# A new prologue for a two-layer transformer kernel on eight cores

## What was changed

- x is loaded in four pieces, each with its own semaphore, and the statistics of a tile wait for its piece alone.
- For layer norm and for the norms of q and k, ScalarE takes a square root (with eps as bias); VectorE takes its reciprocal and one Newton step in place of a seed and three. A throwaway exponential follows the last root on ScalarE.
- Transposes of the normalized input go by pairs of tiles, each pair copied by one ScalarE instruction.
- The q, k, v bias is added by a one-row matmul (row of ones times bias) into the same PSUM bank; ScalarE then copies q, k, v out. The output bias goes the same way, where GpSimd had added it to the residual.
- Rotation runs over pairs of tiles in one instruction, its sum is on VectorE, and k is scaled ahead of q in each tile. The sum of the router biases moves into the prologue.
- TensorE runs dummy matmuls into bank 7: nine before the transposes and five behind each of five waits.
- In layer 1's attention three lists of four semaphores become single counting semaphores.

```diff
     def a_sync(sp):
-        sp.dma_start(xres[:], x.rearrange("(t p) d -> p t d", p=P)).then_inc(x_loaded, 16)
+        for t in range(NT):
+            sp.dma_start(xres[:, t, :], x[t * P:(t + 1) * P, :]).then_inc(x_loaded[t], 16)
         sp.dma_start(w_in[:], a_wqkv).then_inc(a_w_loaded, 16)
-        sp.dma_start(a_b_in[:], to_all(a_bqkv)).then_inc(a_b_loaded, 16)
+        sp.dma_start(a_b_in[:], a_bqkv).then_inc(a_b_loaded, 16)
         sp.dma_start(rope_in[:], a_rope).then_inc(a_rope_loaded, 16)
         sp.dma_start(scales[:], to_all(a_scales)).then_inc(a_rope_loaded, 16)
+        sp.dma_start(rbias[:, 0, :], to_all(b_br)).then_inc(rbias_loaded, 16)
+        sp.dma_start(rbias[:, 1, :], to_all(b_rb)).then_inc(rbias_loaded, 16)
         sp.dma_start(wo_in[:], a_wo).then_inc(a_wo_loaded, 16)
-        sp.dma_start(bo_in[:], to_all(a_bo)).then_inc(a_wo_loaded, 16)
+        sp.dma_start(bo_in[:], a_bo).then_inc(a_wo_loaded, 16)
...
     def a_pool(pool):
         chain = Chain(pool, consts_made)
         make_identity(pool, chain, ident_h[:])
+        pool.memset(eps[:, 0:1], LN_EPS).then_inc(eps_set, 1)
+        pool.memset(eps[:, 1:2], RMS_EPS).then_inc(eps_set, 1)
         chain.done()
         pool.sem_inc(ident_h_made, 1)
-        chain.step(pool.memset(q_pad[:].rearrange("p a b c d -> p (a b c d)"), 0.0))
+        pool.memset(q_pad[:].rearrange("p a b c d -> p (a b c d)"), 0.0).then_inc(q_cleared, 1)
+        chain.step(pool.memset(ones16[:], 1.0))
         chain.step(pool.memset(k_pad[:].rearrange("p a b c -> p (a b c)"), 0.0))
         chain.step(pool.memset(kT[:].rearrange("p a b -> p (a b)"), 0.0))
         chain.done()
...
         pool.memset(b16[:, QK0:QKV0].rearrange("p (g d) -> p g d", d=VW0)[:, :, HD0:VW0], 1.0).then_inc(b16_ready, 1)
         pool.wait_ge(rope_tables_made, 1)
-        for t in range(NT):
-            pool.wait_ge(qkv_ready, t + 1)
+        for p, pair in enumerate(PAIRS):
+            pool.wait_ge(qkv_ready, 2 * p + 2)
             for j, (c0, nh) in enumerate(((0, H0), (D, G0))):
-                src = qkv[:, t, c0:c0 + nh * HD0].rearrange("p (h d) -> p h d", d=HD0)
-                r = rb[:, t, c0:c0 + nh * HD0].rearrange("p (h d) -> p h d", d=HD0)
+                src = qkv[:, pair, c0:c0 + nh * HD0].rearrange("p t (h d) -> p t h d", d=HD0)
+                r = rb[:, pair, c0:c0 + nh * HD0].rearrange("p t (h d) -> p t h d", d=HD0)
                 for to, frm in ((slice(0, HALF0), slice(HALF0, HD0)), (slice(HALF0, HD0), slice(0, HALF0))):
-                    pool.tensor_tensor(r[:, :, to], src[:, :, frm],
-                                       tab_s[:, t, j, to].unsqueeze(1).to_broadcast([P, nh, HALF0]),
+                    pool.tensor_tensor(r[:, :, :, to], src[:, :, :, frm],
+                                       tab_s[:, pair, j, to].unsqueeze(2).to_broadcast([P, 2, nh, HALF0]),
                                        ALU.mult).then_inc(crossed_ready, 1)
-        for t in range(NT):
-            pool.wait_ge(crossed_ready, 4 * (t + 1))
-            pool.wait_ge(straight_ready, 2 * (t + 1))
-            pool.tensor_tensor(ra[:, t, :], ra[:, t, :], rb[:, t, :], ALU.add).then_inc(rot_ready, 1)
         make_identity(pool, chain, ident_b[:])
         make_causal(pool, chain, causal[:])
         make_identity(pool, chain, ident[:])
...
+        pool.wait_ge(a_wo_loaded, 32)
+        pool.tensor_copy(bo16[:], bo_in[:]).then_inc(bo16_ready, 1)
         pool.wait_ge(qk_ready, 2 * NT)
-        pool.wait_ge(a_wo_loaded, 32)
-        chain.step(pool.tensor_copy(bo16[:], bo_in[:]))
-        chain.done()
-        pool.wait_ge(a_xn_ready, NT)
-        pool.tensor_tensor(xres[:], xres[:], bo16[:].unsqueeze(1).to_broadcast([P, NT, D]),
-                           ALU.add).then_inc(a_res_ready, 1)
...
     def a_scalar(act):
+        act.wait_ge(eps_set, 2)
+        act.wait_ge(a_mv_ready, NT)
+        act.activation(ln_std[:], ln["mv"][:, :, 1], ACT.Sqrt, bias=eps[:, 0:1]).then_inc(a_std_ready, 1)
         act.wait_ge(a_w_loaded, 16)
         act.activation(w16[:], w_in[:], ACT.Copy).then_inc(w16_ready, 1)
-        for c in range(NC):
-            act.wait_ge(a_xT_ps, c + 1)
-            act.activation(a_xT[:, c, :], a_ps_t[c][:, 0:S], ACT.Copy).then_inc(a_xT_ready, 1)
+        for p in range(2):
+            act.wait_ge(a_xT_ps, p + 1)
+            act.activation(a_xT[:, :, p * 2 * P:(p + 1) * 2 * P], a_ps_xT[p], ACT.Copy).then_inc(a_xT_ready, 1)
+        for t in range(NT):
+            act.wait_ge(qkv_ps, t + 1)
+            act.activation(qkv[:, t, :], a_ps_qkv[t][:, 0:QKV0], ACT.Copy).then_inc(qkv_ready, 1)
         for t in range(NT):
             act.wait_ge(qkv_ready, t + 1)
             act.activation(sq[:, t, :], qkv[:, t, 0:QK0], ACT.Square).then_inc(sq_ready, 1)
+        act.wait_ge(ms_ready, 2)
+        act.activation(rs_std[:], ms[:], ACT.Sqrt, scale=1.0 / HD0, bias=eps[:, 1:2]).then_inc(rs_std_ready, 1)
+        act.activation(exp_first[:], eps[:, 0:1], ACT.Exp)
         act.wait_ge(a_wo_loaded, 32)
         act.activation(wo16[:], wo_in[:], ACT.Copy).then_inc(wo16_ready, 1)
         b_high_gate_up(act)
...
+    def a_layernorm(dve, chain):
+        rstd, var, steps = ln["rstd"][:], ln["var"][:], ln["sq"][:]
+        for t in range(NT):
+            dve.wait_ge(x_loaded[t], 16)
+            chain.step(dve.bn_stats(ln["stats"][:, t, :], xres[:, t, :]))
+        chain.done()
+        for t in range(NT):
+            dve.bn_aggr(ln["mv"][:, t, :], ln["stats"][:, t, :]).then_inc(a_mv_ready, 1)
+        dve.wait_ge(a_mv_ready, NT)
+        chain.step(dve.tensor_scalar(var, ln["mv"][:, :, 1], LN_EPS, None, ALU.add))
+        dve.wait_ge(a_std_ready, 1)
+        chain.step(dve.reciprocal(rstd, ln_std[:]))
+        chain.done()
+        rsqrt_newton(dve, chain, rstd, var, steps)
+        for t in range(NT):
+            dve.tensor_scalar(a_xn[:, t, :], xres[:, t, :], ln["mv"][:, t, 0:1], ln["rstd"][:, t:t + 1],
+                              ALU.subtract, ALU.mult).then_inc(a_xn_ready, 1)
     def a_vector(dve, chain):
-        dve.wait_ge(x_loaded, 16)
-        layernorm(dve, chain, xres, ln, a_xn, a_xn_ready, range(NT))
-
+        a_layernorm(dve, chain)
         dve.wait_ge(a_rope_loaded, 32)
         for j in range(2):
...
                                                     op0=ALU.mult, op1=ALU.mult))
         chain.done()
         dve.sem_inc(rope_tables_made, 1)
-
-        dve.wait_ge(b16_ready, 1)
-        for t in range(NT):
-            dve.wait_ge(qkv_ps, t + 1)
-            dve.tensor_tensor(qkv[:, t, :], a_ps_qkv[t][:, 0:QKV0], b16[:], ALU.add).then_inc(qkv_ready, 1)
-        for t in range(NT):
-            dve.wait_ge(qkv_ready, t + 1)
+        dve.wait_ge(rbias_loaded, 32)
+        chain.step(dve.tensor_tensor(rbias[:, 0, :], rbias[:, 0, :], rbias[:, 1, :], ALU.add))
+        for p, pair in enumerate(PAIRS):
+            dve.wait_ge(qkv_ready, 2 * p + 2)
             for j, (c0, nh) in enumerate(((0, H0), (D, G0))):
-                src = qkv[:, t, c0:c0 + nh * HD0].rearrange("p (h d) -> p h d", d=HD0)
-                a = ra[:, t, c0:c0 + nh * HD0].rearrange("p (h d) -> p h d", d=HD0)
-                dve.tensor_tensor(a, src, tab_c[:, t, j, :].unsqueeze(1).to_broadcast([P, nh, HD0]),
+                src = qkv[:, pair, c0:c0 + nh * HD0].rearrange("p t (h d) -> p t h d", d=HD0)
+                a = ra[:, pair, c0:c0 + nh * HD0].rearrange("p t (h d) -> p t h d", d=HD0)
+                dve.tensor_tensor(a, src, tab_c[:, pair, j, :].unsqueeze(2).to_broadcast([P, 2, nh, HD0]),
                                   ALU.mult).then_inc(straight_ready, 1)
-        dve.wait_ge(sq_ready, NT)
-        chain.step(dve.tensor_reduce(ms[:], sq[:].rearrange("p t (h d) -> p (t h) d", d=HD0), AX.X, ALU.add))
-        chain.done()
+        heads = H0 + G0
+        for p, pair in enumerate(PAIRS):
+            dve.wait_ge(sq_ready, 2 * p + 2)
+            dve.tensor_reduce(ms[:, 2 * p * heads:2 * (p + 1) * heads],
+                              sq[:, pair, :].rearrange("p t (h d) -> p (t h) d", d=HD0), AX.X, ALU.add).then_inc(ms_ready, 1)
+        def rotated(p):
+            dve.wait_ge(crossed_ready, 4 * (p + 1))
+            dve.wait_ge(straight_ready, 2 * (p + 1))
+            dve.tensor_tensor(ra[:, PAIRS[p], :], ra[:, PAIRS[p], :], rb[:, PAIRS[p], :], ALU.add).then_inc(rot_ready, 1)
+        rotated(0)
+        dve.wait_ge(rs_std_ready, 1)
+        chain.step(dve.reciprocal(rs[:], rs_std[:]))
         chain.step(dve.tensor_scalar(ms[:], ms[:], 1.0 / HD0, RMS_EPS, ALU.mult, ALU.add))
         chain.done()
-
-        rsqrt_seed(dve, chain, rs[:], ms[:], rs_sq[:])
-        for _ in range(3):
-            rsqrt_newton(dve, chain, rs[:], ms[:], rs_sq[:])
+        rsqrt_newton(dve, chain, rs[:], ms[:], rs_sq[:])
+        rotated(1)
         dve.wait_ge(pads_cleared, 1)
+        dve.wait_ge(q_cleared, 1)
         for t in range(NT):
-            dve.wait_ge(rot_ready, t + 1)
```

(107 more changed lines are left out.)

10 lines of the change are left out of this document (4 added, 6 removed).

## The program it belongs to

```python
x = x + L0_attn(layernorm(x))          # 16 heads of 16, 4 key groups, float16
# inside L0_attn:
q = (xh @ wq + bq); k = (xh @ wk + bk); v = (xh @ wv + bv)
q = rmsnorm(q, q_norm_scale); k = rmsnorm(k, k_norm_scale)   # x * rsqrt(mean(x*x) + eps) * scale, by head
q = apply_rope(q, cos, sin) * head_scale; k = apply_rope(k, cos, sin)
probs = softmax(causal(q @ k.T * head_scale))
out = (probs @ v) @ wo + bo
x = x + L0_ffn(layernorm(x)); x = x + L1_attn(layernorm(x)); x = x + L1_ffn(layernorm(x))
```

## The kernel as it stood

| what | value |
|---|---|
| time, median of 3 runs | 391.47 us (391.18 to 391.88) |
| profiled execution: span of the slowest core | 389.3 us |
| spans of the eight cores in it | 385.8 to 389.3 us |
| PE / DVE / ACT / POOL busy | 333.6 / 320.0 / 219.0 / 160.7 us |
| x issued to landed | 0.81 to 6.43 us |
| q, k, v product | 13.98 to 16.73 us |
| first scores of attention | 31.30 us |
| DMA share, 16.7 to 34 us | 0.99 to 1.00, 338 to 340 GB/s |
| granted TensorE clock, 0 to 58 us on this core | 1.00 of 2.4 GHz |

### Its profile

How to read it: one execution, slowest core, us unless ns; L and a number is a source line. 1 busy time by engine, 2 the same in 40 slices (tenths; PEclk the granted TensorE clock), 3 DMA queues, 4 the chain that set the end, 5 groups by cost and what they waited for, 6 DMA issues and landing times.

```text
span 389.3 us, 6974 instructions; the slowest of 8 cores (385.8 to 389.3 us)
## 1 busy us (share of the span) xinstructions
PE 333.6 (86%) x2310; PEld 277.9 (71%) x2310; DVE 320.0 (82%) x806; ACT 219.0 (56%) x474; POOL 160.7 (41%) x149
## 2 busy tenths in 40 slices
PE   0408876899988999886799999999999999988996
PEld 0106544778788999755688888888888888775885
DVE  3797986676766836988989999999999999957786
ACT  2426887678526333354456766666677557662752
POOL 5379504025503200334525455554444525440444
PEclk9999996899999999998899999999999999999999
DMA  5799300000000000055425122332331222000001
GB/s 156 283 330 324 83 2 1 2 2 0 3 2 1 2 0 2 2 169 157 103 88 158 32 54 56 109 85 78 95 79 47 54 56 55 1 3 1 0 2 54
DMA packets 12115, 26.55 MB, mean 68 GB/s; under 512 B 2472, under 2 KB 3888, under 8 KB 11952
## 3 DMA queue, kind: packets, MB, share of 16 engines
q1 hardware_dynamic: 12080, 26.11, 22.8%
HBM read 17.71 MB, written 0.52 MB: 47 GB/s over the span
## 4 chain that ended last, share of the span: by engine, by line
PE 62%; DVE 25%; ACT 5%; issue 5%; DMA 1%; DVEq 0%; ACTq 0%
PE bank L1522 9%; PE bank L1590 8%; PE bank L1620 8%; PE bank L1561 6%; PE bank L1640 6%; PE bank L1607 5%; PE bank L1113 4%; DVE a_nmax L678 3%; PE bank L1959 3%; PE bank L1938 3%; PE bank L1141 3%; DVE c_probs L1456 2%; DMA xres<-x 1%; ACT a_pT L693 1%; DVE b_hid L969 1%
## 5 line engine op out<-in xcount | busy, mean ns | idle before, releaser
L1312 POOL TENSOR_TENSOR c_turn<-c_raw,cosT 128x512 f32<-128x512 f32 (+2 forms) x34 | 42.3, 1244 | 94.7 <-ACT c_raw L1343 92.7
L1270 POOL TENSOR_TENSOR c_w_lo<-c_w_raw,c_high 128x512 fp32r<-128x512 f32 x32 | 47.2, 1482 | 22.7 <-ACT c_high L1264 22.7
L1456 DVE TENSOR_SCALAR c_probs<-c_probs,c_rsum 128x128 f32<-128x128 f32 (+1 forms) x64 | 51.0, 819 | 0.0
L1343 ACT ACTIVATE c_raw<-bank,c_bias 128x512 f32<-128x512 f32 (+2 forms) x34 | 22.5, 663 | 43.5 <-PE bank L1522 43.5
L1620 PE MATMUL bank<-c_pT,c_v 128*128 128x512 f32 (+2 forms) x192 | 45.0, 346 | 0.2 <-DVE c_zT L1467 0.2
L1590 PE MATMUL bank<-c_qkT 128*128 128x128 f32 (+3 forms) x128 | 43.5, 448 | 2.0 <-DVE c_qkT L1431 1.5
L1522 PE MATMUL bank<-c_xT,c_high 128*128 128x512 f32 (+2 forms) x144 | 42.0, 376 | 0.4 <-issue 0.4
L607 ACT ACTIVATE a_probs<-bank,a_nmax 128x128 f16<-128x128 f32 (+1 forms) x64 | 32.0, 527 | 14.9 <-DVE a_nmax L678 13.4
L1360 ACT ACTIVATE c_probs<-bank,c_nmax 128x128 f32<-128x128 f32 (+1 forms) x64 | 33.5, 528 | 11.9 <-DVE c_nmax L1444 10.4
L1113 PE MATMUL bank<-b_gu_hi,b_xT 128*128 128x352 f32 x128 | 36.3, 342 | 2.1 <-DVE b_hid L969 1.8
L1607 PE MATMUL bank<-ident,c_probs 128*128 128x128 f32 x160 | 28.9, 280 | 6.0 <-DVE c_probs L1456 5.1
(11 more groups left out here) (239 smaller groups left out, 897.3 us busy)
## 6 DMA issues: line engine op xcount, KB each, us to landing
c_cross<-c_raw SPq DMA_DIRECT2D x60, 128.0 KB, 2.3
c_w_raw<-in_c SPq DMA_DIRECT2D x1, 4096.0 KB, 29.8
c_w_raw<-in_c SPq DMA_DIRECT2D x4, 1024.0 KB, 5.6
b_gu_raw<-in_b SPq DMA_DIRECT2D x2, 1408.0 KB, 12.3
b_dn_raw<-in_b SPq DMA_DIRECT2D x1, 1664.0 KB, 18.3
d_up_raw<-in_d SPq DMA_DIRECT2D x4, 256.0 KB, 2.9
d_dn_raw<-in_d SPq DMA_DIRECT2D x4, 256.0 KB, 2.8
xres<-x SPq DMA_DIRECT2D x1, 512.0 KB, 5.6
```

What stands on the lines that cost most here:

```text
L1270: pool.tensor_tensor(head_low(h)[:, cols], head_raw(h)[:, cols], head_high(h)[:, cols].bitcast(F32), ALU.subtract).then_inc(w_lo, 1)
L1312: pool.tensor_tensor(turn[:, j, cols], raw[:, h % 2, j, cols], cosT[:, cols], ALU.mult).then_inc((first_cos if first else qk_cos)[j], 1)
L1456: dve.tensor_scalar(pr, pr, c_rsum[:, h % 2, i:i + 1], None, ALU.mult).then_inc(c_probs_ready[i], 1)
```

## On the chip

The kernel now needs 1.4% less time.

The changed kernel takes 385.86 us (median of 4 runs, 385.84 to 386.7) against 391.49 us for the kernel before (median of 4, 391.18 to 391.88): the ratio is 0.9857, with a 95% interval of 0.9837 to 0.9878, 5.6 us less. In the profiled execution the slowest core spans 384.1 us, before it was 389.3.

A forecast was written before the change was run, and what follows sets the result against it. Up to the first scores no engine was taken as throughput-bound: a prologue chain mostly through VectorE set the time. Savings on it, less 0.5 us for ScalarE, came to 7.6 us, giving 383.9 us, range 380.8 to 387.5.

The forecast's parts named there:

- Roots of the q and k norms: Prologue, end of sums to first scaling, 5.05 us: ScalarE root with one Newton step 2.2, rotation sum adds 0.7; 2.1 saved.
- Layer norm: Prologue, statistics to normalized rows: 3.15 us becomes 1.9, and statistics following x's pieces hide about 1 us; 2.3 us saved.
- The product: Prologue: pairwise transposes start it earlier, and its eight matmuls (2.75 us) run faster behind the dummies; 1.5 us saved.
- Squares, straight products and sums: Prologue, behind the product: these gain about 1 us, since ScalarE empties PSUM.
- Router bias: Its sum, 1.34 us between the copies of q and the first maximum, moves out of the way; 1.2 us saved.
- Dummies cost nothing where they fill waits: TensorE's dummy matmuls were claimed to cost nothing where they fill waits.
- ScalarE late for the copies of k: Prologue: ScalarE splits weights only behind roots and exponential's table load, may delay copies of k; 0.5 us against.
- The clock as the way to a loss: A dip to 0.50 where TensorE is busy, some 17 us, loses 8.5 us, ending about 392.4; slower by over 0.2%: 0.03.
- The semaphores of layer 1 change nothing: Layer 1's attention: the changed semaphores were claimed to have no effect.

## Review

### Why the prediction was right, and where it was not

The prediction was 383.9 us with a range of 380.8 to 387.5; the kernel took 385.86, from 391.49. The time fell, and lies inside the range. The main cause of the measured outcome is that VectorE's chain in the prologue became 5.8 us shorter (25.42 to 19.61 us from the end of the statistics to the first maximum, medians; 5.7 to 6.6 us on each core), and attention and what follows moved forward with it. Undone one at a time, the roots of ScalarE give back 1.8 us of it, the moved sum of the router biases 1.6, the dummies 0.7, and the middle of the prologue (q, k, v copied out by ScalarE with the bias from TensorE, rotation by pairs) 0.4 by the first scaling, together 4.5 of 5.8. (The run that undid the middle lost another 0.6 us behind the first scaling, where it changes nothing, because the granted clock of TensorE had fallen to 0.50 there on five of eight cores.) The 0.4 is what squares, sums and rotation gain, less what the one-row bias matmuls cost. Most of the remaining 1.3 us fits the transposes by pairs, which no run undid: in the run with them and without the one-row matmuls, 4.57 us pass from the first normalized row to the end of the product, in the kernel before 5.78. k scaled ahead of q brings at most 0.1 us: from the first scaling to the first transpose of q pass 2.34 us after the change and 2.44 before. Later in the program 1.2 us of the gain was lost again to the output bias.

Point by point:

- **Roots of the q and k norms** (2.1 us saved from the end of the sums to the first scaling, net of the rotation sum). It was 2.10 (5.09 to 2.99). With the roots put back on VectorE that stretch took 4.98 us and the kernel 0.9914 of the time before instead of 0.9857.
- **Layer norm** (root stretch 3.15 to 1.9 us, and 1 us of the statistics hidden, 2.3 saved). This step failed in its first half. The stretch fell by only 0.13 us (3.06 to 2.93), because ScalarE loads its table of square roots for 1.28 us when the last statistics arrive, and VectorE waits 1.50 us. With the table loaded at the start the stretch took 1.79 us. I had priced the root and not the load ahead of it. The statistics ended 0.86 us earlier on the median core and 1.66 on the latest (8.13 to 6.47); with one load put back they ended as late as 9.09.
- **The product** (starts earlier, runs faster behind the dummies, 1.5 us saved). This step failed as a whole: from the first normalized row to the end of the product pass 5.93 us, before 5.78. The pairwise transposes would have started it 1.1 us earlier, but the four one-row bias matmuls, for which the sum had no term, stood in its way. Issued ahead of the transposes they let it start 1.2 us earlier, and the first maximum came 1.23 us earlier. And it was no faster: 2.77 against 2.75 us for eight matmuls, 0.32 us from one to the next.
- **Squares, straight products and sums** (1 us). It was 1.57 from the end of the product to the end of the sums (5.12 to 3.55). With this part undone the same stretch took 5.09 us again.
- **Router bias** (1.2 us). Put back, it made the first maximum 1.56 us later; it took 1.53 us for 8 numbers because a GpSimd instruction held it, where it takes 0.17 us in the prologue of the changed kernel.
- **Dummies cost nothing where they fill waits.** In the chain that held, but they helped behind the product and not in it: without them the 16 transposes of q take 1.89 us instead of 1.07, and the first maximum comes 0.66 us later.
- **ScalarE late for the copies of k** (0.5 us against). It was late and it cost nothing: on core 0 the last transpose of k ends at 24.11 us, ScalarE is still splitting weights and starts the copies at 24.63, and the first scores at 25.71 wait for VectorE's copy of q. From the first scaling to the first maximum 2.16 us were saved in all, where I had put 1.2 less 0.5.
- **Output bias.** The sum had no term for it. Each half's output takes 1.07 us on TensorE instead of 0.47, on the path. With GpSimd adding that bias again it takes 0.47, and the work behind the two halves gains 1.2 us. The kernel's ratio was 0.982 (0.9783 to 0.9856) instead of 0.9857 (0.9837 to 0.9878), which overlap.
- **The clock as the way to a loss.** It did not happen on the whole: the mean granted clock of the cores is 0.960 to 0.982 before and after. On three cores it took a part of the gain, as said below.
- **The semaphores of layer 1 change nothing.** It held: with as much time at 0.50, layer 1 takes 247.2 to 247.8 us with them and 247.3 to 247.4 without, as told below.

In the sum the forecast had 7.6 us. To the first maximum it was 6.7 (0.86 + 5.81), with the misses in layer norm and product partly made up by the middle and the end; less the output bias the last experts of layer 0 were 5.8 us early (medians), and the kernel's time fell by 5.6. That these two agree so well is in part luck, and so is the closeness of the forecast: two steps missed by about 1.1 and 1.6 us and others were larger than forecast. In the profiled pair the cores end only 3.4 to 6.3 us earlier (median 4.3), and the slowest cores 5.2 (389.3 to 384.1).

The rest goes in the first heads of layer 1, on three cores. Each core has stretches there in which the granted clock is 0.50, the level of 1.2 GHz. By core, the time at 0.50 from the start of layer 1 to the end, and the length of that stretch (from ScalarE's first copy for layer 1 to the last instruction), in us:

```
core                          0      1      2      3      4      5      6      7
before, at 0.50             6.8   13.6    3.4    3.4    6.8    6.8   10.2    3.4
before, length            249.7  249.6  247.4  247.3  248.2  249.8  249.8  247.3
after, at 0.50              7.1    6.8    6.8    6.8    6.8    6.8    6.9   13.7
after, length             250.5  249.8  249.7  250.0  248.6  249.7  249.8  249.8
```

The three cores that had 3.4 us at 0.50 before (2, 3 and 7) have 6.8 or more after, and they alone take 2.3 to 2.7 us longer; the other five change by 0.8 us or less. The windows of core 3, first before and then after, with the granted clock as the third number from the end:

```profile
168.00:215.00 47.00, 42.95 (x251) 35.18 (x250) 43.78 (x87) 28.35 (x68) 22.67 (x17) 0.96 0.47 138
```

```profile
162.00:211.00 49.00, 43.84 (x249) 36.16 (x248) 44.32 (x87) 28.09 (x68) 21.69 (x17) 0.93 0.45 131
```

The change does not force the longer form. In the kernel with the output bias back on GpSimd, whose layer 1 is that of the changed kernel, four cores had 3.4 us at 0.50 and took 247.2 to 247.8 us, the other four 6.8 and 248.4 to 249.8. The first four also bear out that the changed semaphores of layer 1 change nothing: before, the same stretch with 3.4 us at 0.50 took 247.3 to 247.4 us. What decides how often a core falls to 0.50 was not tried.

### What to carry to other kernels

A square root on ScalarE is cheap only when its table is already in place: give ScalarE a throwaway of the same function while it waits for the load of x, or the first real one carries 1.28 us. A bias as a one-row matmul is not free where TensorE is on the path (1.2 us in the prologue and 1.2 us in the two outputs here); put it into a wait, as ahead of the transposes, or leave it to an idle engine. Keep small VectorE sums of two SBUF tensors out of stretches in which GpSimd runs long instructions, and in a prologue look at the slowest core's load, not the median's.

### What the runs showed of the hardware

- One-row matmuls between full ones cost more than their columns. In the changed kernel's output the two pairs of 256-column matmuls and two one-row ones take 1.07 us, four full ones alone 0.47, so each one-row matmul adds 0.30 us where a full one adds 0.12 (0.47 / 4). In a row they are no dearer than full ones: in the prologue four of 388 columns start 0.30 to 0.33 us apart, and the full ones behind them too. The Trainium skill, in "TensorEngine Tiling (Array Packing)", section "Key Properties", says that a change of the tiling mode drains TensorE. No run here shows whether a one-row matmul is such a change.
- The granted clock in the records does not tell TensorE's rate in the prologue. The window of the changed kernel around the product reads 1.00, the level of 2.4 GHz (core 0):

```profile
11.50:16.70 5.20, 3.90 (x13) 1.36 (x12) 2.36 (x5) 3.18 (x8) 1.98 (x3) 1.00 1.01 359
```

and yet the product's 388 columns take 0.32 us, 1.2 columns per ns, the level of 1.2 GHz. On core 3 the record reads 0.50 over the product, and its matmuls start 0.32 us apart just the same:

```profile
11.50:14.10 2.60, 2.60 (x8) 0.92 (x7) 0.90 (x4) 1.48 (x3) 0.56 (x1) 0.50 1.01 389
```

The dummies of the same width on core 0, from 16.63 us on, start 0.16 to 0.18 us apart:

```profile
16.63 1.81 PE L762 MATMUL bank<-a_w,ident_h 128*128 128x388 f16 x10 [1.30 <-ACT a_sq L599]
```

The nine dummies at 3.64 us, which on core 0 ended 2.2 us ahead of the transposes, did not bring that rate to the product on any core. On cores 3 and 5 the four one-row matmuls ahead of it did run 0.16 to 0.17 us apart, and then, with TensorE at work since the transposes, the record fell to 0.50.
- The dummies did not always bring the faster rate. In the kernel with one load and the middle as before, all 25 dummies behind the product ran, and yet on five of eight cores the record read 0.50 at the transposes of q, which took 1.89 us in place of 1.07.
